# A graph-attention layer on eight cores: ScalarE's table load, the late chunks' splitting, two half sums and the norm check are moved

## The chip, the cores and the metric

One Trainium2 chip; the program runs on all 8 cores, each working on one of the eight graphs of the batch, with no exchange between them. The metric is the device time of the slowest core in microseconds, as the median of the runs.

## What is computed

```python
h = jnp.maximum(_layernorm(x, axis=-1), 0.0)              # x (8, 1500, 64)
feats   = einsum('bnf,hfo->bhno', h, kernel)              # 4 heads, 16 wide
f_self  = einsum('bnf,hfd->hbnd', h, attention_kernel)
f_other = einsum('bnf,hfd->hbdn', h, attention_kernel_2)
scores  = einsum('hbnd,hbdm->hbnm', f_self, f_other)
masked  = adj * scores                                    # adj (8, 1500, 1500)
masked  = where(masked >= 0, masked, 0.2 * masked) / 4
masked  = masked + where(adj == 0, -1e9, 0)
attn    = softmax(masked, axis=-1) * where(adj == 0, 0, 1)
node    = relu(einsum('bhnm,bhmo->bhno', attn, feats) + bias)
out     = x + concat_heads(node)
```

The adjacency is symmetric, with ones on its diagonal and about 0.5% of ones elsewhere.

## The kernel before

The 1500 nodes are 12 tiles of 125 rows or 3 chunks of 500 columns. A unit is one chunk c of destination nodes with one tile m of source nodes (36 units), and the 4 heads are taken as 2 pairs, so there are 72 steps. `step(i)` gives chunk, tile and pair. Sources stand on the partitions, so scores are (125 x 500) for each of two heads, one PSUM bank each.

A step i runs through four engines:

- TensorE, `first_scores(i)` (L1020, called **first(i)** below): two 64-row products of `other_k` with `self_4k`, that is 4 times the score; `start=True`.
- VectorE, `relu_mask(i)` (L812, **relu(i)**): max(4s, 0) plus the mask, in the banks. One instruction if the two banks are neighbours (L816), otherwise two (L822, "split").
- TensorE, `second_scores(i)` (L1036, **second(i)**): the same products with `self_k`, added into the banks; so the banks hold 5s or s, which is the leaky relu up to a factor.
- ScalarE, `exps(i)` (L663): two Exp of 125x500 into `probs`, a ring of 6 steps (`RING`).
- TensorE, `sum_half(u, half)` (L1040, **a half sum**): for 4 heads, probs x feats into the chunk's accumulator bank `acc`, half of the columns at a time. 72 half sums; with 16 features stands a column of ones that sums the denominators.

TensorE's order is written out at L1082: step i is second(i), first(i+2), any preparation that is listed for this step, and from step 2 on the half sum i-2. Steps 6, 8 and 10 do their preparation ahead of first(i+2). At the end of a chunk VectorE transposes the accumulator (`turn`, L828), behind relu(27) and relu(51), and once at the end; GpSimd finishes chunks 0 and 1 (`finish`), VectorE the last one (`end`).

PSUM has 8 banks. `acc` holds one, at a change of chunk two; the others go round among the scores, 7 at most times and 6 around a change. Which use takes which bank is worked out ahead of the program (`IN_ORDER`, `take`), and `bank_free` makes TensorE wait for the reader of the use before. TensorE's queue is in order: what waits holds up all behind it.

Prologue. The projections need more than fp16, so each is made as a high and a low fp16 part, four copies of which stand on the partitions. For chunk 0 they are the four "early" products (`make_early`, L959); ScalarE reads each (`read_high`), VectorE subtracts (`stack`, L792) into `self_k` and `other_k`, and makes `self_4k` from `self_k` (`early_times_4`, L797). Chunks 1 and 2 go another way: `make_hT`, `make_proj`, `make_feats` on TensorE at the steps of `PE_AT`; ScalarE copies the projection (L646, between the two exps of the step); GpSimd makes the high part (L509) and the low part (L512); SyncE spreads them with 8 DMAs a chunk (`spread`, L417) over `other_k` and `self_k`; GpSimd makes `self_4k` from that (L517). first(8) and first(16) wait for the spreads of `other_k`. GpSimd also makes the masks, one a unit (L525), from `adj_f`, which SyncE loads.

Table. ScalarE starts with the Sqrt table (for the first chunk's layernorm), reads hT (L626), then loads the Exp table (L697).

Check of the norms. GpSimd squares the high parts; at the very end TensorE sums them (`make_norm`, L979), ScalarE reads off how far they exceed a limit (`excess`, L652), TensorE turns it (`turn_top`, L993), and VectorE makes a flag (L858). Every engine loads the flag into a register (`by_flag`, L379) and branches over a second, general path, which is taken only for large inputs; here it is not. The branches are at L1098 (TensorE), L897 (VectorE), L717 (ScalarE) and L436 (SyncE); L85 is what closes the program on every engine.

## Time and profile before

| | us |
|---|---|
| median of 3 runs | 112.89 (112.31 to 115.08) |
| the profiled execution | 112.47 |
| its span on the slowest core (core 4) | 110.6 (cores: 109.7 to 110.6) |

Times within a view are us from the start of the span. The span runs from the first to the last instruction of a core; the rest of the 112.47 lies around it. In a timeline row stand start, duration, engine, line and operation, what it writes and reads, how many were merged, and in brackets for how long its engine idled before and what ended that. Two instructions of one engine overlap by some 0.1 us, so that the pitch is less than the duration. A q behind an engine's name is its sequencer: waits, branches, DMA issues.

### The profile page before, as it was taken

The page shows a single profiled execution, that of the slowest core. Times are in us where ns is not written, and L with a number is a line of the kernel's source. Part 1 is how long each engine was busy: PE and PEld are TensorE (multiplying, and loading weights), DVE is VectorE, ACT ScalarE, POOL GpSimd, SP SyncE. Part 2 cuts the span into 40 slices and gives each one's busy share as a digit, 9 for nine tenths or more (in the row PEclk, how much of TensorE's full clock was granted, in tenths as well). Part 3 has the DMA queues.
Part 4 walks back from the last instruction along what each step waited for, and adds up shares of the span by engine and source line. Part 5 has one row for each costly group of instructions (what it writes and reads, how often), then busy time and mean ns, then how long its engine had stood idle before and what let it go on. Part 6 is the DMA issues. An engine that isn't in the chain of part 4 may idle for free.

```text
span 110.6 us, 2592 instructions; the slowest of 8 cores (109.7 to 110.6 us)
## 1 busy us (share of the span) xinstructions
PE 97.3 (88%) x937; PEld 33.8 (31%) x937; DVE 95.0 (86%) x116; ACT 88.6 (80%) x174; POOL 65.7 (59%) x102
## 2 busy tenths in 40 slices
PE   5959888969999999999999999999999999998200
PEld 2334424323422333333333333333333333333000
DVE  3688999857869999999999999999999999991800
ACT  2449779987879999997899999999889999997200
POOL 6429919960899959989889999981993000000000
PEclk9999999999999999999999999999999999999975
DMA  2999970438334889736055000001001000000020
GB/s 85 213 283 298 321 259 34 99 89 249 130 93 109 230 275 336 263 110 266 0 142 234 0 0 0 6 0 47 3 6 47 0 0 6 0 0 0 3 59 6
DMA packets 4035, 11.90 MB, mean 108 GB/s; under 512 B 818, under 2 KB 2546, under 8 KB 4018
## 3 DMA queue, kind: packets, MB, share of 16 engines
q1 hardware_dynamic: 3714, 11.40, 33.5%
q10 hardware_dynamic: 304, 0.30, 1.1%
q8 instruction: 8, 0.13, 0.5%
q14 instruction: 9, 0.07, 0.2%
HBM read 10.27 MB, written 0.39 MB: 96 GB/s over the span
## 4 chain that ended last, share of the span: by engine, by line
PE 65%; DVE 9%; DMA 6%; ACT 5%; POOL 4%; issue 3%; SPq 2%; DVEq 0%
PE ring_ps L1016 32%; PE ring_ps L1055 31%; DMA other_k<-low 3%; POOL high L509 3%; DMA x_sb<-x 3%; DVE ring_ps L816 2%; SPq L417 2%; DVE self_k L792 1%; ACT L697 1%; ACT probs L669 1%; ACT proj_sb L646 1%; POOL low L512 1%; DVE turned L828 1%; PE ring_ps L965 1%; DVE other_k L792 1%
## 5 line engine op out<-in xcount | busy, mean ns | idle before, releaser
L669 ACT ACTIVATE probs<-ring_ps 125x500 f32<-125x500 f32 x142 | 76.0, 586 | 7.6 <-PE ring_ps L1016 3.9
L816 DVE SCALAR_TENSOR_TENSOR ring_ps<-ring_ps,mask 125x1000 f32<-125x1000 f32 x63 | 71.6, 1202 | 3.6 <-PE ring_ps L1016 2.0
L1055 PE MATMUL ring_ps<-probs,feats 125*32 125x256 f32 (+1 forms) x576 | 45.1, 386 | 0.5 <-ACT probs L669 0.2
L1016 PE MATMUL ring_ps<-self_k,other_k 64*125 64x500 f16 x144 | 30.6, 422 | 0.7 <-DVE ring_ps L816 0.7
L1016 PE MATMUL ring_ps<-self_4k,other_k 64*125 64x500 f16 x144 | 27.5, 377 | 1.6 <-DMA other_k<-low 0.7
L525 POOL TENSOR_SCALAR mask<-adj_f 125x500 bf16<-125x500 f32 x36 | 21.1, 608 | 2.0 <-DMA adj_f<-adj_t 1.3
L1055 PEld LDWEIGHTS ring_ps<-probs,feats 125*32 125x32 f32 x576 | 11.4, 108 | 25.1 <-issue 14.5
L1016 PEld LDWEIGHTS ring_ps<-self_k,other_k 64*125 64x125 f16 x144 | 9.5, 129 | 29.3 <-DVE ring_ps L816 24.4
L1016 PEld LDWEIGHTS ring_ps<-self_4k,other_k 64*125 64x125 f16 x144 | 10.8, 130 | 4.4 <-ACT probs L669 2.7
L822 DVE SCALAR_TENSOR_TENSOR ring_ps<-ring_ps,mask 125x500 f32<-125x500 f32 x18 | 11.4, 681 | 0.1
L509 POOL TENSOR_SCALAR high<-proj_sb 128x500 f16<-128x500 f32 x2 | 3.0, 1484 | 6.3 <-ACT proj_sb L646 6.3
L555 POOL TENSOR_TENSOR norm_sq<-clipped 128x500 bf16<-128x500 f16 x6 | 6.1, 1019 | 0.5
L571 POOL TENSOR_TENSOR rec<-den,minus_one 128x16 f32<-128x16 f32 x2 | 5.9, 2932 | 0.2
L1063 PE MATMUL ring_ps<-warm 128*128 128x512 bf16 x13 | 4.4, 514 | 1.2 <-DVE warm L861 1.2
L517 POOL TENSOR_SCALAR self_4k<-self_k 128x1000 f16<-128x1000 f16 x2 | 5.4, 2710 | 0.2
L828 DVE STREAM_TRANSPOSE turned<-ring_ps 128x512 f32<-128x512 f32 x3 | 2.1, 712 | 2.6 <-PE ring_ps L1055 2.6
L552 POOL TENSOR_SCALAR clipped<-high 128x500 f16<-128x500 f16 x6 | 3.6, 603 | 0.5
L962 PE MATMUL ring_ps<-hT,w_sb 128*128 128x500 f32 x8 | 3.6, 592 | 0.3 <-ACT hT L626 0.3
L687 ACT ACT_TABLE_LOAD x1 | 1.3, 1283 | 2.0 <-issue 2.0
L1063 PEld LDWEIGHTS ring_ps<-warm 128*128 128x128 bf16 x13 | 1.5, 126 | 3.6 <-issue 1.9
L477 POOL TENSOR_SCALAR w_kept<-w_sb 128x192 f32<-128x192 f32 x1 | 0.4, 415 | 3.7 <-DMA w_sb<-w 3.7
L749 DVE TENSOR_REDUCE sums<-x_sb 125x4 f32<-125x256 f32 x3 | 1.2, 413 | 1.4 <-DMA x_sb<-x 1.4
(100 smaller groups left out, 60.7 us busy)
## 6 DMA issues: line engine op xcount, KB each, us to landing
adj_f<-adj_t SPq DMA_DIRECT2D x9, 1000.0 KB, 6.8
x_sp<-x_spans SPq DMA_DIRECT2D x1, 384.0 KB, 13.7
x_sb<-x SPq DMA_DIRECT2D x1, 256.0 KB, 3.9
out<-res SPq DMA_DIRECT2D x2, 128.0 KB, 1.7
other_k<-high SPq DMA_DIRECT2D x4, 62.5 KB, 2.0
other_k<-low SPq DMA_DIRECT2D x4, 62.5 KB, 2.1
self_k<-high SPq DMA_DIRECT2D x4, 62.5 KB, 2.3
self_k<-low SPq DMA_DIRECT2D x4, 62.5 KB, 2.5
```

Of the source, the lines that this page charges most:

```text
L509: nc.gpsimd.tensor_scalar(high[:, BLOCKS + k - 1, :], proj_sb[:, k - 1, :], 1.0, None, ALU.mult)\
L517: nc.gpsimd.tensor_scalar(self_4k[:, k, :, :], self_k[:, k, :, :], 4.0, None, ALU.mult)\
L525: nc.gpsimd.tensor_scalar(mask[:, u, :], adj_f[0:P, g % ADJ_RING, CN * m:CN * m + CN], -1.0, MASK, ALU.add, ALU.mult).then_inc(mask_made, 1)
L552: nc.gpsimd.tensor_scalar(clipped[:, :], high[:, n, :], CLIP, -CLIP, ALU.min, ALU.max)\
L555: nc.gpsimd.tensor_tensor(norm_sq[:, n, :], clipped[:, :], clipped[:, :], ALU.mult)\
L571: nc.gpsimd.tensor_tensor(rec[:, c, :], den[:, c, :], minus_one[:, :], ALU.pow).then_inc(den_g, 1)
L669: nc.scalar.activation(probs[:, i % RING, hh, :], bank_of(("score", i, hh))[0:P, 0:CN], ACT.Exp, scale=EXP_SCALE).then_inc(exp_made, 1)
L816: ins = nc.vector.scalar_tensor_tensor(both, both, 0.0, mask[:, i // PAIRS, :].unsqueeze(1).to_broadcast([P, 2, CN]), ALU.max, ALU.add)
L822: ins = nc.vector.scalar_tensor_tensor(one, one, 0.0, mask[:, i // PAIRS, :], ALU.max, ALU.add)
L1016: ins = mm(bank_of(("score", i, hh))[0:P, 0:CN], other_k[rows(hh), m // JT, pr, tile(m % JT)], moving[rows(hh), c, pr, :], start=first, st ...
L1055: ins = mm(acc_of(c)[32 * h:32 * h + OC, part], feats[:, m, h, :], probs[:, (PAIRS * u + pr) % RING, hh, part], start=m == 0 and half == 0 ...
L1063: mm(acc_of(n % CHUNKS), warm[:, 0:128], warm[:, :], start=True, stop=True)
```

## The change

- ScalarE loads the Exp table ahead of `read_hT(0)` instead of behind it.
- Chunk 0: the SELF parts are stacked straight as `self_4k` (ScalarE scales the high part by `minus_4low`), and `self_k` is made from it by a multiplication with 0.25 behind relu(0) (`quarter_self`). VectorE's `norm_eps(2)` becomes an Identity of ScalarE.
- Chunks 1 and 2: ScalarE writes the high part from the bank, behind both exps of the step. The low part of chunk 1 is VectorE's, behind relu(2), from the bank; that of chunk 2 stays with GpSimd, behind mask 11, from a copy that ScalarE makes too. hT(2) and proj(2) move from steps 6 and 8 to 4 and 7, and all preparations stand behind first(i+2). They take the bank that the next score takes, where before they took one further on.
- Half sums: none at steps 4 and 7, two at steps 29 and 71. The transposes move from 27 and 51 to behind relu(29) and relu(52). `probs` has 8 steps.
- Norm and flag: `norm` on TensorE at step 52, its reader on ScalarE behind exps(53), `top` on TensorE at step 55, the flag on VectorE behind relu(57). By the bank plan `norm` takes bank 1, which score(55) takes next, and `top` bank 0, which score(58) takes next.
- `by_flag` stands ahead of the last work of ScalarE, VectorE and SyncE (there ahead of all stores). One warm-up product of TensorE less.

The diff, cut to its core ("..." where lines are left out):

```diff
...
 BANKS = 8
-RING = 6
+RING = 8
 GROUPS = UNITS // JT
...
-PE_AT = {0: ("proj", 1), 1: ("feats", 1), 6: ("hT", 2), 8: ("proj", 2), 10: ("feats", 2)}
-PE_EARLY = (6, 8, 10)
-LATE_PROJ_AT = 5
+PE_AT = {0: ("proj", 1), 1: ("feats", 1), 4: ("hT", 2), 7: ("proj", 2), 10: ("feats", 2), 52: ("norm",), 55: ("top",)}
+ACT_AT = {**{i: PE_AT[i] for i in (0, 1, 4, 7, 10)}, 53: ("norm",)}
+DVE_AT = {2: ("proj", 1), 57: ("top",)}
+NO_SUM, TWO_SUMS = (4, 7), (29, 71)
+LATE_PROJ_AT, LATE_TIMES_4_AT = 11, {13: 1, 19: 2}
 CHUNK_STEPS = STEPS // CHUNKS
-SUM_LAG, TURN_LAG = 2, 3
-WARM, WARM_HT = 13, 2
-FIRST_BANK = 5
-OTHER_BANK = {("hT", 0): 0, ("early", 0): 1, ("early", 1): 2, ("early", 2): 3, ("early", 3): 4, ("feats", 0): 7,
-              ("hT", 1): 4, ("proj", 1): 7, ("feats", 1): 7}
+WARM, WARM_HT = 12, 2
+FIRST_BANK = 1
+IN_FRONT = (("hT", 0), None, ("early", 0), ("early", 1), ("early", 2), ("early", 3), ("hT", 1))
+OTHER_BANK = {use: (FIRST_BANK + n) % (BANKS - 1) for n, use in enumerate(IN_FRONT)}
+OTHER_BANK.update({("feats", 0): BANKS - 1, ("proj", 1): BANKS - 1, ("feats", 1): BANKS - 1})
...
-        USES = [("hT", 0), ("hT", 1)] + [PE_AT[i] for i in sorted(PE_AT)] + [("norm",), ("top",)]
+        USES = [("hT", 0), ("hT", 1)] + [PE_AT[i] for i in sorted(PE_AT)]
+        def sums_at(i):
+            return 0 if i < 2 or i in NO_SUM else 2 if i in TWO_SUMS else 1
+        SUM_STEP = [i for i in range(STEPS + 8) for _ in range(sums_at(i))][:2 * UNITS]
+        FIRST_SUM = [SUM_STEP[CHUNK_STEPS * c] for c in range(CHUNKS)]
+        TURN_AT = {SUM_STEP[CHUNK_STEPS * (c + 1) - 1] + 2: c for c in range(CHUNKS - 1)}
...
             own = [PE_AT[i]] if i in PE_AT else []
-            IN_ORDER += own + later if i in PE_EARLY else later + own
-            if i % CHUNK_STEPS == SUM_LAG:
-                IN_ORDER.append(("acc", i // CHUNK_STEPS))
-            if i >= CHUNK_STEPS and i % CHUNK_STEPS == TURN_LAG:
-                IN_ORDER.append(("turned", i // CHUNK_STEPS - 1))
-        IN_ORDER += [("norm",), ("top",)]
+            IN_ORDER += later + own
+            if i in FIRST_SUM:
+                IN_ORDER.append(("acc", FIRST_SUM.index(i)))
+            if i in TURN_AT:
+                IN_ORDER.append(("turned", TURN_AT[i]))
...
             else:
-                take(use, OTHER_BANK.get(use, after(after(next_bank)) if use in PE_AT.values() else next_bank))
-                if use == ("norm",):
-                    next_bank = after(next_bank)
+                take(use, OTHER_BANK.get(use, next_bank))
...
             elif last[0] == "proj":
-                eng.wait_ge(proj_copied, last[1])
+                if last[1] == 1:
+                    eng.wait_ge(low_made[0], 1)
+                else:
+                    eng.wait_ge(proj_copied, 1)
             elif last[0] == "feats":
...
                 sp.dma_start(adj_f[:, g % ADJ_RING, :], adj_t[g]).then_inc(adj_loaded[g], 16)
+            go = by_flag(sp)
             sp.wait_ge(bias_loaded, 16)
...
                 store(sp, n)
-            go = by_flag(sp)
             all_stored(sp)
...
-            def part_proj(k):
-                pool.wait_ge(proj_copied, k)
-                nc.gpsimd.tensor_scalar(high[:, BLOCKS + k - 1, :], proj_sb[:, k - 1, :], 1.0, None, ALU.mult)\
-                  .then_inc(high_late[k - 1], 1)
-                pool.wait_ge(high_late[k - 1], 1)
-                nc.gpsimd.tensor_tensor(low[:, k - 1, :], proj_sb[:, k - 1, :], high[:, BLOCKS + k - 1, :],
-                                        ALU.subtract).then_inc(low_made[k - 1], 1)
+            def take_low_late():
+                pool.wait_ge(proj_copied, 1)
+                pool.wait_ge(high_late[1], 1)
+                nc.gpsimd.tensor_tensor(low[:, 1, :], proj_sb[:, :], high[:, BLOCKS + 1, :], ALU.subtract)\
+                  .then_inc(low_made[1], 1)
...
             make_mask(1)
+            rstd_of(2)
             make_mask(2)
-            part_proj(1)
-            rstd_of(2)
             make_mask(3)
...
                 if u == LATE_PROJ_AT:
-                    part_proj(2)
+                    take_low_late()
                 if u == 8:
...
                     make_limit()
-                if u == 10:
-                    late_times_4(1)
-                if u == 18:
-                    late_times_4(2)
+                if u in LATE_TIMES_4_AT:
+                    late_times_4(LATE_TIMES_4_AT[u])
                 if u >= 20 and done < SPLITS:
...
             def read_high(n, bank):
-                nc.scalar.activation(high[:, n, :], bank[:, 0:CN], ACT.Copy).then_inc(high_made, 1)
+                nc.scalar.activation(high[:, n, :], bank[:, 0:CN], ACT.Copy,
+                                     scale=minus_4low[:, :] if EARLY[n][0] == SELF else 1.0).then_inc(high_made, 1)
...
                 elif use[0] == "proj":
+                    k = use[1]
                     act.wait_ge(prep_made, made(use))
-                    nc.scalar.activation(proj_sb[:, use[1] - 1, :], bank_of(use)[:, 0:CN], ACT.Copy)\
-                      .then_inc(proj_copied, 1)
+                    nc.scalar.activation(high[:, BLOCKS + k - 1, :], bank_of(use)[:, 0:CN], ACT.Copy)\
+                      .then_inc(high_late[k - 1], 1)
+                    if k == 2:
+                        nc.scalar.activation(proj_sb[:, :], bank_of(use)[:, 0:CN], ACT.Copy).then_inc(proj_copied, 1)
                 elif use[0] == "norm":
...
-            def read_now(i):
-                if i in PE_AT:
-                    prepare(PE_AT[i])
             def exps(i):
...
             nc.scalar.activation(ident_16[:, :], ident[:, :], ACT.Copy).then_inc(ident_16_made, 1)
-            act.wait_ge(const_v, 3)
+            act.wait_ge(const_v, 4)
             nc.scalar.activation(take_off[:, :], ident[:, :], ACT.Copy, scale=minus_low[:, OTHER:OTHER + 1])\
...
             nc.scalar.activation(std[:, :], var_s[:, 0:JT], ACT.Sqrt, scale=1.0 / F, bias=eps[:, :]).then_inc(std_made, 1)
-            read_hT(0)
             act.wait_ge(table_primed, 1)
             nc.scalar.activation(primed[:, :], eps[0:1, :], ACT.Exp).then_inc(table_primed, 1)
+            read_hT(0)
             for n in range(len(EARLY)):
...
                 square_tile(2 * JT + n)
+            act.wait_ge(squares, JT)
+            nc.scalar.activation(var_e[:, 2 * JT:], var_s[:, 2 * JT:], ACT.Identity, scale=1.0 / F, bias=eps[:, :])\
+              .then_inc(var_late, 1)
             act.wait_ge(taken_off, 1)
...
                 exps(i)
-            prepare(("norm",))
+                if i in ACT_AT:
+                    prepare(ACT_AT[i])
+            go = by_flag(act)
             act.wait_ge(table_primed, 2)
...
             store(act, len(ENDS) - 1)
-            go = by_flag(act)
...
                 side, pr = EARLY[n]
-                dst = self_k if side == SELF else other_k
                 dve.wait_ge(high_made, n + 1)
-                nc.vector.scalar_tensor_tensor(dst[:, 0, pr, :], high[:, n, :], minus_low[:, side:side + 1],
-                                               bank_of(("early", n))[:, 0:CN], ALU.mult, ALU.add).then_inc(stacked, 1)
-            def early_times_4(pr):
+                if side == SELF:
+                    nc.vector.scalar_tensor_tensor(self_4k[:, 0, pr, :], bank_of(("early", n))[:, 0:CN], 4.0,
+                                                   high[:, n, :], ALU.mult, ALU.add).then_inc(stacked, 1)
+                else:
+                    nc.vector.scalar_tensor_tensor(other_k[:, 0, pr, :], high[:, n, :], minus_low[:, side:side + 1],
+                                                   bank_of(("early", n))[:, 0:CN], ALU.mult, ALU.add).then_inc(stacked, 1)
+            def quarter_self(pr):
                 dve.wait_ge(stacked, EARLY.index((SELF, pr)) + 1)
-                nc.vector.tensor_scalar(self_4k[:, 0, pr, :], self_k[:, 0, pr, :], 4.0, None, ALU.mult)\
-                  .then_inc(times_4, 1)
+                nc.vector.tensor_scalar(self_k[:, 0, pr, :], self_4k[:, 0, pr, :], 0.25, None, ALU.mult)\
+                  .then_inc(quartered, 1)
...
                                                    quarter[:, 3:4], ALU.mult, ALU.subtract).then_inc(const_v, 1)
+                dve.wait_ge(const_v, 2)
+                nc.vector.tensor_scalar(minus_4low[:, :], minus_low[:, SELF:SELF + 1], 4.0, None, ALU.mult)\
+                  .then_inc(const_v, 1)
+            def take_low(k):
+                dve.wait_ge(high_late[k - 1], 1)
+                nc.vector.tensor_tensor(low[:, k - 1, :], bank_of(("proj", k))[:, 0:CN], high[:, BLOCKS + k - 1, :],
+                                        ALU.subtract).then_inc(low_made[k - 1], 1)
...
             def prepare(use):
-                if use[0] == "top":
+                if use[0] == "proj":
+                    take_low(use[1])
+                elif use[0] == "top":
                     dve.wait_ge(prep_made, made(use))
...
             stack(1)
-            early_times_4(0)
             stack(2)
-            early_times_4(1)
-            norm_eps(2)
             for i in range(STEPS):
                 relu_mask(i)
-                if i >= CHUNK_STEPS and i % CHUNK_STEPS == TURN_LAG:
-                    turn(i // CHUNK_STEPS - 1)
+                if i == 0:
+                    quarter_self(0)
+                    quarter_self(1)
+                if i in TURN_AT:
+                    turn(TURN_AT[i])
+                if i in DVE_AT:
+                    prepare(DVE_AT[i])
+            go = by_flag(dve)
             turn(CHUNKS - 1)
...
             end("relu", 1)
-            prepare(("top",))
-            go = by_flag(dve)
...
                 pe.wait_ge(relu_v, i + 1)
+                if i < PAIRS:
+                    pe.wait_ge(quartered, i + 1)
                 scores(i, self_k, False).then_inc(second_s, 1)
...
             half = 0
-            for i in range(STEPS + 2):
+            for i in range(SUM_STEP[-1] + 1):
                 if i < STEPS:
                     second_scores(i)
-                if i in PE_EARLY:
-                    prepare(PE_AT[i])
                 if i + 2 < STEPS:
                     first_scores(i + 2)
-                if i in PE_AT and i not in PE_EARLY:
+                if i in PE_AT:
                     prepare(PE_AT[i])
-                if i >= 2:
+                while half < 2 * UNITS and SUM_STEP[half] == i:
                     sum_half(half // 2, half % 2)
                     half += 1
-            prepare(("norm",))
-            prepare(("top",))
             go = by_flag(pe)
...
...
```

## Rows read from the trace of the kernel before

**Rows 1.** The page: busy time of each engine; the clock granted in 40 slices.
```profile
PE 97.3 (88%) x937; PEld 33.8 (31%) x937; DVE 95.0 (86%) x116; ACT 88.6 (80%) x174; POOL 65.7 (59%) x102
...
PEclk9999999999999999999999999999999999999975
```

**Rows 2.** Timeline of TensorE around the first change of chunk: start us, us, line.
```profile
48.31 0.43 PE L1016 MATMUL ring_ps<-self_k,other_k 64*125 64x500 f16 x2
48.58 0.37 PE L1016 MATMUL ring_ps<-self_4k,other_k 64*125 64x500 f16 x2
48.88 0.64 PE L1055 MATMUL ring_ps<-probs,feats 125*32 125x256 f32 x8
49.45 0.42 PE L1016 MATMUL ring_ps<-self_k,other_k 64*125 64x500 f16 x2
49.99 0.42 PE L1016 MATMUL ring_ps<-self_4k,other_k 64*125 64x500 f16 x2
...
54.72 0.42 PE L1016 MATMUL ring_ps<-self_k,other_k 64*125 64x500 f16 x2
```

**Rows 3.** Timeline of VectorE: stacking, first relus, two stalls.
```profile
9.96 0.73 DVE L792 SCALAR_TENSOR_TENSOR self_k<-high,minus_low,ring_ps 128x500 f16<-128x500 f16 x1 [0.40 <-ACT high L633]
...
13.62 4.51 DVE L816 SCALAR_TENSOR_TENSOR ring_ps<-ring_ps,mask 125x1000 f32<-125x1000 f32 x4
...
24.58 2.35 DVE L816 SCALAR_TENSOR_TENSOR ring_ps<-ring_ps,mask 125x1000 f32<-125x1000 f32 x2 [1.12 <-PE ring_ps L1016]
...
31.31 6.74 DVE L816 SCALAR_TENSOR_TENSOR ring_ps<-ring_ps,mask 125x1000 f32<-125x1000 f32 x6 [1.28 <-POOL mask L525]
```

**Rows 4.** Timeline of ScalarE: read of hT, Exp table load, first instruction with it.
```profile
7.28 0.58 ACT L626 ACTIVATE hT<-ring_ps 64x500 f32<-64x500 f32 x1 [1.44 <-PE ring_ps L953]
7.87 1.28 ACT L697 ACT_TABLE_LOAD   x1
...
9.17 0.20 ACT L697 ACTIVATE primed<-eps 1x1 f32<-1x1 f32 x1
```

**Rows 5.** Timeline of TensorE in the prologue: second(0), first(8), second(12).
```profile
14.87 0.42 PE L1016 MATMUL ring_ps<-self_k,other_k 64*125 64x500 f16 x2 [0.49 <-DVE ring_ps L816]
...
24.11 0.43 PE L1016 MATMUL ring_ps<-self_4k,other_k 64*125 64x500 f16 x2 [0.72 <-DMA other_k<-low]
...
32.57 0.42 PE L1016 MATMUL ring_ps<-self_k,other_k 64*125 64x500 f16 x2 [0.22 <-DVE ring_ps L816]
```

**Rows 6.** The chain that ended last: high part on GpSimd, landing of a spread.
```profile
16.74 1.50 POOL high L509
...
20.21 3.77 DMA other_k<-low
```

**Rows 7.** Timeline of the end, all engines.
```profile
100.27 0.42 PE L1016 MATMUL ring_ps<-self_k,other_k 64*125 64x500 f16 x2
...
100.74 1.07 ACT L675 ACTIVATE probs<-ring_ps 125x512 f32<-125x512 f32 x2
...
102.32 0.42 PE L988 MATMUL ring_ps<-norm_sq,head_ones 128*32 128x500 bf16 x4
...
102.59 0.72 DVE L828 STREAM_TRANSPOSE turned<-ring_ps 128x512 f32<-128x512 f32 x1 [2.58 <-PE ring_ps L1055]
...
102.99 0.68 ACT L652 ACTIVATE excess<-ring_ps,minus_safe 128x500 bf16<-128x500 f32 x1 [1.18 <-PE ring_ps L990]
...
103.90 0.19 PE L995 MATMUL ring_ps<-one,top 128*1 128x1 f32 x2 [0.96 <-ACT excess L652]
...
105.08 0.14 DVE L858 TENSOR_SCALAR flag<-ring_ps 1x1 int32<-1x1 f32 x1
```

**Rows 8.** Single lines: TensorE's branch, VectorE's branch, VectorE's drain (min/median/max ns, start).
```profile
L1098 PEldq COMPARE_BRANCH  x1: 4164/4164/4164, 106.1 to 106.1; - x1
...
L897 DVEq COMPARE_BRANCH  x1: 72/72/72, 106.1 to 106.1; - x1
...
L85 DVEq DRAIN  x1: 64/64/64, 109.0 to 109.0; - x1
```

36 lines of the change are left out of this document (19 added, 17 removed).

## The prediction

> **What bounds the kernel now.** I read the page's busy row, then a whole step on TensorE's timeline, then the waits that lengthen single steps, and last the instructions behind the last useful one. TensorE is busy 97.3 us of 110.6 and VectorE 95.0 [rows 1]. Step i is: second(i), the 64x500 products that add self_k; first(i+2); one half sum. From 48.31 to 49.45 this takes 1.14, made of 0.27, 0.30 and 0.57 [rows 2]; the other half is 0.02 cheaper, so the pitch is 1.125. VectorE's relu pitch is (6.74 - 1.20)/5 = 1.11 [rows 3], ScalarE's exps start 0.47 behind second(i) and go at 1.07 - 0.59 = 0.48 each, 0.96 a step [rows 7]. So in the steady stretch TensorE sets the time with VectorE right beside it, nothing lost there is won back, and a gain must come from single waits. Second(0) is at 14.87 and second(12) at 32.57 [rows 5]: 17.7 where twelve pitches are 13.5, so 4.2 is lost in the prologue. The first change of chunk takes 5.27 for four steps (49.45 to 54.72) [rows 2], 0.77 too much; the second, with the same pattern, I take at 0.7. Second(71) is at 100.27, the last transpose at 102.59, the flag at 105.08 [rows 7]. Then TensorE's branch over the unused general path lasts 4.16, from 106.1 to 110.3, and the span ends at 110.6, 0.3 later; VectorE branches at 106.1 and drains at 109.0 [rows 8]. This tail of 8.0 behind the transpose is the one place where time is plainly to be had.
>
> **Prologue.** The Exp load costs 1.28 and ends before VectorE's stacking begins [rows 4]. Ahead of the first read it runs from 5.85 to 7.13, beside VectorE and the transposes; the read is due at 7.28, so it costs 0 to 0.1, and ScalarE's first high part comes a little earlier. VectorE loses two times-4 operations and var_e ahead of relu(0). stack(0) starts about 9.8, stack(1) 10.6, stack(2) 11.45 (it waits for ScalarE's third high part), pitch 0.65 from [rows 3], so relu(0) starts at 12.1 instead of 13.62. But the two quarterings, about 0.55 each, follow it, and relu(1) starts at 14.3 against 14.7. Second(0) comes when TensorE is done with hT(1), 14.3, a gain of 0.55 on [rows 5].
> Most of that goes again. ScalarE now writes the high part straight from the bank at 15.85 to 16.45, where GpSimd took 1.50 from 16.74 [rows 6], so the spreads start 1.8 earlier. The low part is VectorE's behind relu(2): start 16.55, priced like the stack row, 0.73, since no row shows this subtraction and the stack reads and writes the same kinds of tile (bounds 0.6 and GpSimd's 1.50 for the high part). feats(1) shares the bank and so waits for it until 17.3: second(2) comes at 17.9 instead of 17.3, and second(3) at 19.0 as before. hT(2) no longer waits for GpSimd, but takes the bank that first(7) wants, and ScalarE reads it only after both exps(4): first(7) at 22.25, 0.9 late. The last low spread is issued about 18.4; with the 3.77 that it took before [rows 6] it lands at 22.2, ahead of first(8) at 23.4, so the DMA wait of 24.11 [rows 5] is gone. proj(2) at step 7 blocks first(10) until ScalarE has made two reads, 26.85, 1.3 late. The mask wait of 1.28 at 31.31 [rows 3] goes too, since GpSimd is rid of both high parts. Steps 4 and 7 carry no sum. I arrive at second(12) = 31.7 to 31.8: **-0.8**. The bounds are 0 (two bank waits as long as the old stalls) and -3.0 (both hidden, 0.9 and 1.3).
>
> **First change of chunk.** Scores have six banks instead of seven for three steps. Then first(i+2) waits for both exps of step i-1: 49.99 instead of 49.72 [rows 2]. The new order keeps two such waits, hides VectorE's 0.72 transpose behind step 29, and pays a second half sum there, 0.45 to 0.57. Four steps come to about 5.65 instead of 5.27: **+0.4**. The other moved sum stands in step 71, where TensorE waits anyway for the last exps, which end 1.5 behind second(71) [rows 7], so it costs 0 to 0.3; I take **+0.05**. Had that wait not been, it would cost 0.45. Two steps more than before have split relus behind step 57, and split steps come in pairs: one instruction more a step, bounded by the 0.09 that relus overlap (1.20 - 1.11) [rows 3], against TensorE's 0.015 of room: **+0.05**.
>
> **Norm and flag in steps 52 to 57.** Here I see the loss.
> Step 52: first(54) waits 0.3 for exps(51), the norm then for the bank of score(52), and costs 0.45 (seven products, four side by side from 102.32 [rows 7], so two passes of 0.21): about 1.0 over the pitch, with VectorE's transpose hidden under it.
> Step 53: the norm takes bank 1, and score(55) takes the same bank next. first(55) is issued right behind second(53), at T + 0.26, but the norm's reader stands on ScalarE behind exps(53). Those start at T + 0.47 and take 0.96; the reader starts at T + 1.43, and from 102.99 to 103.90 is 0.91 from its start to TensorE's next product [rows 7]. So first(55) goes at T + 2.3. The half sum of step 53 and second(54) stand behind it in TensorE's queue, though both could run, and relu(55) waits too. Second(54) is at T + 3.25, 2.1 over the pitch.
> Step 55: six banks once more, 0.3, and top with its small product, 0.1.
> Step 56: score(58) takes top's bank, which is free when VectorE has made the flag behind relu(57). relu(57) starts 0.47 behind first(57) [rows 3, 5], takes 1.2, the flag 0.14: first(58) is 0.5 to 0.6 late.
> Together 1.0 + 2.1 + 0.4 + 0.6 = 4.1, less the 0.7 that this change of chunk cost before: **+3.4**. Below, if ScalarE's reader came right behind exps(52), 2.0 of it would go; above, 0.5 more if these waits throw ScalarE late as well. The norm's inputs are no limit: GpSimd makes them ahead of its finish(1), which waits for the second transpose, made in this very step.
>
> **Tail.** Every engine loads the flag before its last work: SyncE, ahead of the stores, then holds two stores back until step 57, which are needed only at the end; ScalarE and VectorE have it while they wait for the last sums. TensorE loads it behind its last sum, 0.5 ahead of the transpose; from the flag made (105.22) to the branch (106.1) is 0.9, so its branch runs from transpose + 0.4 to + 4.6. VectorE's last output is made 2.6 behind the transpose [rows 7]; its branch follows at once, and its drain 2.9 later if the gap from 106.1 to 109.0 [rows 8] belongs to the branch: transpose + 5.5, end + 5.8 instead of + 8.0. SyncE's wait for the last store ends earlier than that. **-2.2**. If VectorE's gap did not move with its branch, TensorE's would end it at + 4.9: -3.1.
> The Trainium skill, Runtime: NRT & Kernel Launch, section Instruction fetch mechanics, says that a taken branch whose target lies beyond the fetched pages waits for a DMA fetch of the target; by that rule VectorE's gap does belong to its branch and the tail gives 2.2, without it 3.1. The trace shows 4.16 inside TensorE's branch and, for VectorE, a 0.07 branch with an unlabelled gap behind it.
>
> **Sum.** -0.8 + 0.4 + 0.05 + 0.05 + 3.4 - 2.2 = +0.9 on the profiled execution, 112.5 (span 110.6): 113.4. The median of the runs is 0.4 above it, so 113.8.
>
> **Rivals.**
> A, the other side: the norm does not hold first(55), because ScalarE's reader is done before T + 0.3. Then 2.1 goes from step 53, the sum is -1.2, and the time 111.7 at the median. It decides from 0.9 of the 2.1 hidden. For it speaks only that ScalarE has 0.16 spare per step, against it the order in its queue. 0.10.
> B: the prologue's bank waits at first(7) and first(10) are hidden, 0.9 and 1.3: 111.6. VectorE idles there in my walk, and ScalarE's order speaks against it. 0.08.
> C: TensorE's branch stays the end, for its fetch takes longer when made alone or waits for the others' drains. The tail then gives nothing: 116.0. For it: only one execution of this branch, 4.16, stands in the row. 0.07.
> D: the clock falls. It is granted at 90% or more in 38 of the 40 slices and lower in the last two [rows 1], where TensorE has no product left; step 53 leaves it idle for 2 us amid work. If it fell all the same, a few steps at 1.2 GHz would double TensorE's 1.1 each: about 117. 0.05.
> E: a table switch that costs more than its load. The row has 1.28 and the next activation right behind it [rows 4]; twice that would put the first read at 8.5 instead of 7.28, and everything 1.2 later: 115.0. 0.03.
> The Trainium skill, ScalarE: Activation LUTs, section What ACT_TABLE_LOAD costs, gives 2.66 for a switch, a drain included, which by an estimate from it is rival E. The trace does not agree: 1.28.
> F: the tail gives 3.1, VectorE's gap being none of its branch: 112.9. 0.08.
> The forecast itself: 0.59, its own range 113.0 to 114.8.
>
> **How the numbers follow.** 2% (2.3 us) is about what a measurement of this kernel can tell from no change. Faster by that, under 110.6, needs A and B together or more: 0.04. Slower, over 115.15: C, D, half of E and what lies above the forecast's own range: 0.16. Within: 0.80. The range takes in A, B, E and F and leaves out C and D: 111.6 to 115.4.
>
> **What would show it.** Right: a wait of about 2 us of TensorE on ScalarE's excess before first(55), one of about 0.6 on the flag, second(0) near 14.3, second(12) near 31.8, relu(0) near 12.1, VectorE's drain the last one and behind TensorE's. Wrong: first(55) less than 1 us late, second(12) outside 31 to 32.6, a branch of TensorE that still ends 7 us behind the transpose, or a granted clock under 1.00 between 77 and 90.

## The result and the profile after

The median went from 112.95 us (10 runs) to **114.34 us** (10 runs, 113.83 to 114.87), a ratio of **1.0173 [1.0127, 1.022]**: slower, by about 1.7%, and the interval reaches just past 2%. Here and below a ratio leaves out the executions that ran in a state of lower clock, so it is not the ratio of the medians: without them it is 112.4 before and 114.4 after, 1.95 us more. The prediction was 113.8, in a range of 111.6 to 115.4.

The profiled execution took 113.67 us, its slowest core 111.9 against 110.6 before. The cores' spans and mean granted clocks:

```profile
core 0: 110.8 us, clock 0.989
core 1: 110.2 us, clock 0.991
core 2: 111.5 us, clock 0.973
core 3: 111.9 us, clock 0.976
core 4: 110.5 us, clock 0.987
core 5: 109.8 us, clock 0.988
core 6: 111.6 us, clock 0.977
core 7: 111.8 us, clock 0.976
```

Four cores lie at 109.8 to 110.8 with a clock near 0.99, the other four at 111.5 to 111.9 with 0.975. The page of core 3 shows where the clock was lost (rows 1 had nothing below 9 ahead of the last two slices):

```profile
PE 97.3 (87%) x936; PEld 33.7 (30%) x936; DVE 95.2 (85%) x119; ACT 88.9 (79%) x176; POOL 62.1 (55%) x101
...
PEclk9999999999999999999999999999976999999996
```

The engines' busy times are those of [rows 1] to within 0.4 us, GpSimd's apart, which gave the high parts away. So the change is one of waits (and, on four cores, of the clock). The way from second(0) to second(71), cut into pieces by the starts of the second products on TensorE's timeline, says where they are. After has two columns, one for the cores that kept the clock (core 4) and one for those that did not (core 3):

| us | before, core 4 | after, core 4 | after, core 3 |
|---|---|---|---|
| start to second(0) | 14.87 | 13.82 | 14.23 |
| second(0) to second(12) | 17.70 | 17.26 | 17.27 |
| second(12) to second(51) | 44.65 | 44.97 | 44.97 |
| second(51) to second(58) | 8.52 | 11.84 | 12.97 |
| second(58) to second(71) | 14.53 | 14.40 | 14.40 |
| second(71) to the end | 10.37 | 8.26 | 8.03 |

Core 4 is at the high end of before between second(0) and second(12): three of the eight cores stand at 17.0 there and five at 17.5 to 17.7. The table's largest difference rests before on these rows of core 4, second(51) and second(58):

```profile
77.22 0.42 PE L1016 MATMUL ring_ps<-self_k,other_k 64*125 64x500 f16 x2
...
85.74 0.42 PE L1016 MATMUL ring_ps<-self_k,other_k 64*125 64x500 f16 x2
```

**Prologue**, TensorE of core 3: second(0), the wait of feats(1) for the low part, first(7), first(8), first(10), second(12), to be read beside [rows 5]:

```profile
14.23 0.43 PE L1043 MATMUL ring_ps<-self_k,other_k 64*125 64x500 f16 x2
...
17.13 0.24 PE L1001 MATMUL ring_ps<-w_high,hT_late 128*125 128x64 f16 x1 [0.91 <-DVE low L830]
...
22.05 0.42 PE L1043 MATMUL ring_ps<-self_4k,other_k 64*125 64x500 f16 x2 [0.75 <-ACT hT_late L641]
...
23.23 0.37 PE L1043 MATMUL ring_ps<-self_4k,other_k 64*125 64x500 f16 x2
...
26.63 0.42 PE L1043 MATMUL ring_ps<-self_4k,other_k 64*125 64x500 f16 x2 [1.03 <-ACT proj_sb L663]
...
31.50 0.42 PE L1043 MATMUL ring_ps<-self_k,other_k 64*125 64x500 f16 x2
```

First(8) has no wait left, where [rows 5] had 0.72 on the spread, and the masks hold nobody up any more. In their place stand the three bank waits: 0.91, 0.75, 1.03. VectorE of the same core, with relu(0), both quarterings (13.22 to 14.02, 0.80) and the low part:

```profile
12.12 1.20 DVE L839 SCALAR_TENSOR_TENSOR ring_ps<-ring_ps,mask 125x1000 f32<-125x1000 f32 x1
13.22 0.70 DVE L811 TENSOR_SCALAR self_k<-self_4k 128x500 f16<-128x500 f16 x2
14.02 2.31 DVE L839 SCALAR_TENSOR_TENSOR ring_ps<-ring_ps,mask 125x1000 f32<-125x1000 f32 x2
16.40 0.68 DVE L830 TENSOR_TENSOR low<-ring_ps,high 128x500 f16<-128x500 f32 x1
```

ScalarE: the table load is done before the read of hT is due (7.28 in [rows 4], 7.29 here):

```profile
5.87 1.28 ACT L706 ACT_TABLE_LOAD   x1
...
7.29 0.58 ACT L638 ACTIVATE hT<-ring_ps 64x500 f32<-64x500 f32 x1
```

**Steps 52 to 57**, TensorE of core 3. The rows are second(52), the norm, second(53), first(55), second(54), second(55), second(56), first(58), second(57):

```profile
77.60 0.42 PE L1043 MATMUL ring_ps<-self_k,other_k 64*125 64x500 f16 x2
...
78.71 0.40 PE L1015 MATMUL ring_ps<-norm_sq,head_ones 128*32 128x500 bf16 x4
...
79.65 0.42 PE L1043 MATMUL ring_ps<-self_k,other_k 64*125 64x500 f16 x2
81.90 0.42 PE L1043 MATMUL ring_ps<-self_4k,other_k 64*125 64x500 f16 x2 [1.82 <-ACT excess L668]
...
82.96 0.68 PE L1043 MATMUL ring_ps<-self_k,other_k 64*125 64x500 f16 x2
...
84.95 0.67 PE L1043 MATMUL ring_ps<-self_k,other_k 64*125 64x500 f16 x2
...
86.56 0.42 PE L1043 MATMUL ring_ps<-self_k,other_k 64*125 64x500 f16 x2
87.40 0.42 PE L1043 MATMUL ring_ps<-self_4k,other_k 64*125 64x500 f16 x2 [0.42 <-DVE flag L883]
...
88.30 0.43 PE L1043 MATMUL ring_ps<-self_k,other_k 64*125 64x500 f16 x2
```

First(55) starts 2.25 behind second(53), and TensorE idles for 1.82 of it. What it waits for, on ScalarE, stands behind exps(53):

```profile
80.12 1.07 ACT L681 ACTIVATE probs<-ring_ps 125x500 f32<-125x500 f32 x2 [0.98 <-PE ring_ps L1043]
81.07 0.68 ACT L668 ACTIVATE excess<-ring_ps,minus_safe 128x500 bf16<-128x500 f32 x1
```

The 0.68 and 0.67 of second(54) and second(55) are the same products as the 0.42 of the others. Windows of core 3 (the window, its length, busy time and count of PE, PEld, DVE, ACT and POOL, the granted clock, the DMA share and GB/s):

```profile
82.00:83.00 1.00, 1.00 (x12) 0.23 (x12) 0.63 (x1) 0.00 (x0) 0.91 (x2) 0.81 0.00 0
...
85.00:86.00 1.00, 1.00 (x11) 0.26 (x8) 0.30 (x1) 0.33 (x1) 0.00 (x0) 0.50 0.00 0
```

TensorE ran at 1.2 GHz instead of 2.4 for 3.4 us, from 82.6 on, once. Cores 2, 6 and 7 show the same, from 81.6 to 82.7 on; cores 0, 1, 4 and 5 stay at full clock there. The profile is one execution of twelve on record; in each of them two to six cores have a mean clock below 0.98, and the slowest core is always one of these (0.960 to 0.976). On core 4 the same steps read:

```profile
79.23 0.42 PE L1043 MATMUL ring_ps<-self_k,other_k 64*125 64x500 f16 x2
81.47 0.42 PE L1043 MATMUL ring_ps<-self_4k,other_k 64*125 64x500 f16 x2 [1.82 <-ACT excess L668]
...
82.39 0.42 PE L1043 MATMUL ring_ps<-self_k,other_k 64*125 64x500 f16 x2
```

The wait is the same 1.82 on both; the low clock adds 12.97 - 11.84 = 1.1.

**Tail.** The last transpose and the store, then single lines (min/median/max ns, start): the branches of TensorE and VectorE, the drains.

```profile
106.21 0.72 DVE L851 STREAM_TRANSPOSE turned<-ring_ps 128x512 f32<-128x512 f32 x1 [2.46 <-PE ring_ps L1083]
...
108.59 0.33 SPq L398 DMA_DIRECT2D out<-res  x1
```

```profile
L1122 PEldq COMPARE_BRANCH  x1: 3644/3644/3644, 106.4 to 106.4; - x1
...
L923 DVEq COMPARE_BRANCH  x1: 72/72/72, 108.4 to 108.4; - x1
...
L87 PEldq DRAIN  x1: 38/38/38, 110.1 to 110.1; - x1
L87 DVEq DRAIN  x1: 27/27/27, 111.3 to 111.3; - x1
L87 SPq DRAIN  x1: 7/7/7, 111.6 to 111.6; - x1
```

TensorE's branch lies beside VectorE's last work. From the transpose to the end of the span it is 5.7 instead of the 8.0 of [rows 7, 8]. VectorE's branch stands at 108.4, and 2.9 behind it comes its drain, as in [rows 8].

### The profile page after: what moved, and what is told of

Read it like the earlier page. It is cut to its first block, busy times and chain, and to the rows that moved or that the text cites. A ratio compares the mean times of both kernels' runs of the same rounds, so it can differ in the third digit from the quotient of the medians.

```text
span 111.9 us, 2596 instructions; the slowest of 8 cores (109.8 to 111.9 us)
## 1 busy us (share of the span) xinstructions
PE 97.3 (87%) x936; PEld 33.7 (30%) x936; DVE 95.2 (85%) x119; ACT 88.9 (79%) x176; POOL 62.1 (55%) x101
## 4 chain that ended last, share of the span: by engine, by line
PE 74%; ACT 12%; DVE 5%; issue 3%; DMA 3%; ACTq 0%
PE ring_ps L1043 35%; PE ring_ps L1083 35%; ACT probs L681 4%; DMA x_sb<-x 3%; ACT high L645 2%; ACT L706 1%; PE ring_ps L988 1%; ACT hT_late L641 1%; PE ring_ps L999 1%; PE ring_ps L1001 1%; DVE turned L851 1%; ACT squared L691 1%; DVE low L830 1%; ACT excess L668 1%; ACT high L660 1%
## 5 line engine op out<-in xcount | busy, mean ns | idle before, releaser
L839 DVE SCALAR_TENSOR_TENSOR ring_ps<-ring_ps,mask 125x1000 f32<-125x1000 f32 x61 | 69.9, 1202 | 6.5 <-PE ring_ps L1043 6.3
L1043 PE MATMUL ring_ps<-self_k,other_k 64*125 64x500 f16 x144 | 31.1, 429 | 0.0
L1083 PEld LDWEIGHTS ring_ps<-probs,feats 125*32 125x32 f32 x576 | 12.0, 108 | 23.7 <-issue 13.7
L845 DVE SCALAR_TENSOR_TENSOR ring_ps<-ring_ps,mask 125x500 f32<-125x500 f32 x22 | 13.8, 680 | 0.5 <-PE ring_ps L1043 0.5
L583 POOL TENSOR_SCALAR den<-turned 128x16 f32<-128x16 f32 x2 | 0.5, 259 | 5.6 <-DVE turned L851 5.5
L527 POOL TENSOR_TENSOR low<-proj_sb,high 128x500 f16<-128x500 f32 x1 | 1.1, 1138 | 3.6 <-ACT proj_sb L663 3.6
L645 ACT ACTIVATE high<-ring_ps,minus_4low 128x500 f16<-128x500 f32 x2 | 1.4, 679 | 1.3 <-PE ring_ps L988 1.3
```

The lines of the kernel that those rows point to most:

```text
L645: nc.scalar.activation(high[:, n, :], bank[:, 0:CN], ACT.Copy, scale=minus_4low[:, :] if EARLY[n][0] == SELF else 1.0).then_inc(high_made, 1)
L839: ins = nc.vector.scalar_tensor_tensor(both, both, 0.0, mask[:, i // PAIRS, :].unsqueeze(1).to_broadcast([P, 2, CN]), ALU.max, ALU.add)
L845: ins = nc.vector.scalar_tensor_tensor(one, one, 0.0, mask[:, i // PAIRS, :], ALU.max, ALU.add)
L1043: ins = mm(bank_of(("score", i, hh))[0:P, 0:CN], other_k[rows(hh), m // JT, pr, tile(m % JT)], moving[rows(hh), c, pr, :], start=first, st ...
L1083: ins = mm(acc_of(c)[32 * h:32 * h + OC, part], feats[:, m, h, :], probs[:, (PAIRS * u + pr) % RING, hh, part], start=m == 0 and half == 0 ...
```

## The experiments

The theory on trial: the time goes in steps 52 to 57, by the order of the queues (the norm's bank is the one first(55) wants, and its reader stands a step late on ScalarE), and the low clock follows from TensorE's idleness in that wait. Its rivals are that norm and flag cost this wherever and however they are read, and that the loss sits elsewhere or in the clock by itself. Each expectation names what would tell them apart.

All runs are compared with the kernel before on the same chip. Three chips served: before had 112.0 us beside e1 to e4, 111.84 beside e5 to e8, and 112.07 beside e9 and e10. Where two runs stand beside different chips, the ratios are compared and not the times. The pieces of the way are read from one execution of each, and nearly all of its cores agree on them within 0.1 us unless a spread is given.

### e1: the norm's reader one step earlier

```diff
-ACT_AT = {**{i: PE_AT[i] for i in (0, 1, 4, 7, 10)}, 53: ("norm",)}
+ACT_AT = {**{i: PE_AT[i] for i in (0, 1, 4, 7, 10)}, 52: ("norm",)}
```

> The changed kernel with one edit: ScalarE reads the norm behind exps(52) instead of exps(53). Theory S (the wait of first(55) for ScalarE's read is the loss, and the low clock on four of the eight cores follows from TensorE's idle time there): second(54) comes 1.2 to 1.5 us behind second(53) instead of 3.16 to 3.31, the granted clock stays full on all cores, the slowest core gains 1.9 to 3.2 us: 111.2 to 112.4. Rival R (the loss lies in the six banks, the transpose and the second use of the bank around step 53, whoever reads the norm): second(54) stays over 2.6 us behind second(53) and the time at 113.5 or more. Rival K (the low clock has a cause of its own, such as the norm's seven products): the wait goes but the clock still falls to half for some 3 us on some cores, 112.4 to 113.

111.48 us, ratio 0.9962 [0.9939, 0.9985]. TensorE, core 1: second(53), first(55), second(54):

```profile
80.33 0.42 PE L1043 MATMUL ring_ps<-self_k,other_k 64*125 64x500 f16 x2
80.86 0.42 PE L1043 MATMUL ring_ps<-self_4k,other_k 64*125 64x500 f16 x2
...
81.78 0.42 PE L1043 MATMUL ring_ps<-self_k,other_k 64*125 64x500 f16 x2
```

First(55) comes 0.53 behind second(53) instead of 2.25. Second(51) to second(58) is 10.12 on all eight cores, 1.72 less than at full clock after and 2.85 less than core 3, and no core shows the low clock ahead of its last product. One number in one table is thus worth 2.1% of the time (1.0173 to 0.9962), more than the whole change lost, and the order in ScalarE's queue is shown to be the cause.

### e2: the flag one step earlier as well

```diff
-DVE_AT = {2: ("proj", 1), 57: ("top",)}
+DVE_AT = {2: ("proj", 1), 56: ("top",)}
```

> As e1_reader_52, and VectorE makes the flag behind relu(56) instead of relu(57). Theory S (first(58) waits for the flag by 0.6 us, as it waits for the top): another 0.5 to 0.6 us below e1_reader_52, and second(57) 1.1 to 1.2 behind second(56) instead of 1.74. Rival R: no difference to e1_reader_52, because the wait of first(58) hides one that comes behind it.

110.66 us, ratio 0.9881 [0.9839, 0.9923]. Second(56) and first(58) of core 5:

```profile
83.99 0.42 PE L1043 MATMUL ring_ps<-self_k,other_k 64*125 64x500 f16 x2
84.25 0.37 PE L1043 MATMUL ring_ps<-self_4k,other_k 64*125 64x500 f16 x2
```

0.26 apart and no wait, where after has 0.84. Second(51) to second(58) falls from 10.12 to 9.50, by the 0.6 that was expected.

### e3: norm and flag back at the end

The whole fourth item of the change undone, with the loads of the flag: `norm` and `top` go behind the last sum, their readers and `by_flag` behind the last work of their engines.

```diff
-PE_AT = {0: ("proj", 1), 1: ("feats", 1), 4: ("hT", 2), 7: ("proj", 2), 10: ("feats", 2), 52: ("norm",), 55: ("top",)}
+PE_AT = {0: ("proj", 1), 1: ("feats", 1), 4: ("hT", 2), 7: ("proj", 2), 10: ("feats", 2)}
...
+            prepare(("norm",))
+            prepare(("top",))
             go = by_flag(pe)
```

> The changed kernel with the norm, its reader, top, the flag and the loads of the flag put back to the end, as before; all else as changed. Theory S (the norm in the middle costs 3.4 us and more through the clock, and the early flag gives 2.3 at the end): tail of 8.0 us again from the last transpose to the end of the span, second(58) about 3.4 us earlier, no low clock before the end, so 1.1 to 2.4 us faster than the changed kernel and 0 to 0.5 below the kernel before: 112.0 to 113.2. Rival T (the early flag gives nothing and the prologue pays for all): 110.5 to 111.5.

111.61 us, ratio 0.9969 [0.9927, 1.0011]: below the times that were expected, by up to 0.4, as was the kernel before on this chip. Second(51) to second(58) is 8.58, that of before, and second(71) to the end is 10.0 to 10.5, that of before too. Norm and flag early therefore cost 11.84 - 8.58 = 3.3 at full clock and 4.4 on a core at the low one, and give 2.4 at the end (medians of the cores, 10.3 and 7.95).

### e4: TensorE's branch held until VectorE's output is made

```diff
+            pe.wait_ge(out_v, 2)
             go = by_flag(pe)
```

> The changed kernel with one wait more: TensorE loads the flag only when VectorE has made the last output, so its branch comes as late as before. Theory S (the tail of before was TensorE's branch over the unused path, which the early flag lets it do while VectorE still works): TensorE's branch of 3.3 to 4.3 us ends last, the tail grows from 5.7 to about 7.9 us, the time by 2.0 to 2.4: 116.2 to 116.8. Rival V (the tail shrank because the stores or the other engines' ends come earlier): no change, 114.3.

116.03 us, ratio 1.0358 [1.0314, 1.0402]: 0.2 below the times that were expected. Single lines of core 4:

```profile
L87 DVEq DRAIN  x1: 61/61/61, 112.1 to 112.1; - x1
...
L87 PEldq DRAIN  x1: 73/73/73, 114.4 to 114.4; - x1
...
L1123 PEldq COMPARE_BRANCH  x1: 4004/4004/4004, 110.3 to 110.3; - x1
```

Second(71) to the end is 9.6 to 10.2 instead of 7.8 to 8.3. TensorE's branch lasts 3.4 to 4.0 on the eight cores; after it is 3.3 to 3.8, and before, where all engines branch within a microsecond, 3.8 to 4.3. So its length hardly moves, and it is where it stands that decides: the tail's gain is shown to be the branch moved under VectorE's last work. In this execution seven of eight cores had the low clock from step 53 on (three for twice as long, 6.8 us), though the program is that of after up to there. Whether a core falls varies from one execution to the next.

### e5: on e2, ScalarE's reads of steps 4, 7 and 10 between the exps

```diff
                                              scale=EXP_SCALE).then_inc(exp_made, 1)
+                        if hh == 0 and i in (4, 7, 10):
+                            prepare(ACT_AT[i])
```

> e2_reader_52_flag_56, and ScalarE makes its reads of steps 4, 7 and 10 (hT(2), proj(2), feats(2)) between the two exps of the step, as before, instead of behind both. Theory S (first(7) and first(10) wait for these reads, 0.9 and 1.3 us): first(7) and first(10) come 0.5 us earlier each, second(12) 0.7 to 0.9 earlier behind second(0), 16.4 to 16.6 instead of 17.25, the time 0.7 to 0.9 below e2. Rival W (the second exp, then later, holds up the scores two steps on by as much): second(12) moves by less than 0.3 and the time with it.

110.36 us, ratio 0.9857 [0.9768, 0.9947]; the interval overlaps that of e2, but the trace is plain. First(7) and first(10) of core 7:

```profile
21.84 0.42 PE L1045 MATMUL ring_ps<-self_4k,other_k 64*125 64x500 f16 x2 [0.32 <-ACT hT_late L641]
...
26.20 0.42 PE L1045 MATMUL ring_ps<-self_4k,other_k 64*125 64x500 f16 x2 [0.80 <-ACT proj_sb L663]
```

Second(0) to second(12) is 16.61 instead of 17.26, on all cores, and the rest is as in e2. The gain of 0.65 is just short of the 0.7 to 0.9 that was expected. The bank waits at first(7) and first(10) are real, and 0.65 of them is the place of a read in ScalarE's order.

### e6: on e2, the half sums back in their steps

```diff
-NO_SUM, TWO_SUMS = (4, 7), (29, 71)
+NO_SUM, TWO_SUMS = (), ()
```

> e2_reader_52_flag_56 with the half sums put back: one in each step from step 2 on, none left out at 4 and 7, none doubled at 29 and 71; the transposes go back to behind relu(27) and relu(51) with them, and three more steps have split relus. Theory S (at steps 4 and 7 a sum would lie beside TensorE's wait for ScalarE, so moving it gives nothing there, and at 29 it costs 0.45): second(12) as in e2 within 0.2, four steps at the first change of chunk 4.8 us instead of 5.6, the time 0.2 to 0.5 below e2. Rival M (the moved sums pay in the prologue): second(12) 0.4 to 0.9 later behind second(0), the time 0 to 0.5 above e2.

109.9 us, ratio 0.9856 [0.9774, 0.9937]; the interval overlaps that of e2 here too. The edit also takes the transposes back to relu(27) and relu(51), and with them the steps whose relus are split. Second(0) to second(12) stays 17.26: to leave two sums out of the prologue had brought nothing, since they fit into the waits of TensorE that stand there (at first(7) 0.18 is left of 0.75, at first(10) 0.48 of 1.03). Second(12) to second(51) falls from 44.97 to 44.29 (before: 44.65); from there to second(58) it is 9.58 instead of 9.50. The whole way from second(0) to second(71) falls by 0.54, a little more than was expected.

### e7: on e2, the Exp table again behind the read of hT

```diff
+            read_hT(0)
             act.wait_ge(table_primed, 1)
             nc.scalar.activation(primed[:, :], eps[0:1, :], ACT.Exp).then_inc(table_primed, 1)
-            read_hT(0)
```

> e2_reader_52_flag_56 with the Exp table loaded behind the first read of hT again. Theory S (the load of 1.28 us was hidden but for ScalarE's first high part, and the second high part, which waits for TensorE's product, sets the stack): relu(0) within 0.2 us of where it is, the time as e2 within 0.2. Rival P (the load was on the path of the prologue): relu(0) and the time 0.5 to 1.3 us later than in e2.

110.6 us, ratio 0.9909 [0.987, 0.9949], within e2's interval. Second(0) starts at 13.7 to 14.5, median 14.0, in e2 at 13.6 to 14.5, median 14.1. The first item of the change, the table load, is worth nothing measurable; that second(0) comes 0.65 earlier than before (medians of the cores, 14.7 and 14.1) is left to the rest of the prologue; VectorE's two operations less ahead of relu(0) are the likely reason, which was not tried alone.

### e8: on the changed kernel, step 53's half sum ahead of first(55)

```diff
+                if i == 53:
+                    sum_half(half // 2, half % 2)
+                    half += 1
                 if i + 2 < STEPS:
```

> The changed kernel with one edit: at step 53 TensorE does its half sum ahead of first(55), that is inside the wait for ScalarE's read of the norm instead of behind it; the reader stays behind exps(53). Theory S (the wait of 2.1 us is idle time in front of runnable work): second(54) 2.6 instead of 3.16 us behind second(53) where the clock is full, so 0.5 to 0.6 us; and if the low clock on some cores comes of TensorE's idle time, fewer cores show it, another 0 to 1.3 us: the time 0.5 to 1.9 below the changed kernel. Rival K (the low clock comes of something else in these steps): as many cores at half clock as in the changed kernel, 3 to 7 of 8.

112.52 us, ratio 1.0059 [1.0031, 1.0088]. TensorE, core 3, where second(53) started at 79.31: the half sum, first(55):

```profile
79.66 0.64 PE L1083 MATMUL ring_ps<-probs,feats 125*32 125x256 f32 x8
81.55 0.42 PE L1043 MATMUL ring_ps<-self_4k,other_k 64*125 64x500 f16 x2 [1.25 <-ACT excess L668]
```

First(55) is as late as after, 2.24 behind second(53), but TensorE idles for 1.25 instead of 1.82, and only one core of eight (core 7) shows the low clock. Second(54) follows 2.50 behind second(53) instead of 3.16, but second(57) comes 0.28 later behind second(56), so the second(51) to second(58) way is 11.45, just 0.39 less than after at full clock. The ratio fell by 1.1%, 1.3 us. Most of the difference is clock: seven cores kept it, and core 7 lost 0.6 by it (12.08) and not 1.1. It is the slowest core of this execution all the same.

### e9: all four: reader at 52, flag at 56, reads between the exps, sums back

```diff
-ACT_AT = {**{i: PE_AT[i] for i in (0, 1, 4, 7, 10)}, 53: ("norm",)}
-DVE_AT = {2: ("proj", 1), 57: ("top",)}
-NO_SUM, TWO_SUMS = (4, 7), (29, 71)
+ACT_AT = {**{i: PE_AT[i] for i in (0, 1, 4, 7, 10)}, 52: ("norm",)}
+DVE_AT = {2: ("proj", 1), 56: ("top",)}
+NO_SUM, TWO_SUMS = (), ()
...
+                        if hh == 0 and i in (4, 7, 10):
+                            prepare(ACT_AT[i])
```

> The changed kernel with the four edits that helped alone: reader of the norm behind exps(52), flag behind relu(56), ScalarE's reads of steps 4, 7, 10 between the exps, half sums one a step. Theory S (they act at different waits, but the two of the prologue share one: with ScalarE's reads earlier, a sum at steps 4 and 7 is less well hidden): second(12) 16.6 to 16.9 behind second(0), second(32) 22.1 to 22.6 behind second(0), the time 0.5 to 1.0 below e2_reader_52_flag_56, 0.976 to 0.981 of the kernel before. Rival W (the gains of the prologue do not add at all): 0.984 to 0.986.

109.65 us, ratio **0.9755 [0.9699, 0.9812]**. (For second(32) the expectation says behind second(0) where second(12) was meant; it came 22.85 behind second(12), a little above what was expected.) Second(0) to second(12) is 16.77 on six cores and 17.09 on two, 0.16 more than in e5 at best: with the reads earlier there is less of a wait for the two sums to fit into. To second(51) 44.25 to 44.30, to second(58) 9.58 to 9.63, to second(71) 14.53; the end 7.8 to 8.2 behind it. No core shows the low clock ahead of its last product.

### e10: e9 with the norm at step 62, away from the change of chunk

```diff
-PE_AT = {0: ("proj", 1), 1: ("feats", 1), 4: ("hT", 2), 7: ("proj", 2), 10: ("feats", 2), 52: ("norm",), 55: ("top",)}
-ACT_AT = {**{i: PE_AT[i] for i in (0, 1, 4, 7, 10)}, 52: ("norm",)}
-DVE_AT = {2: ("proj", 1), 56: ("top",)}
+PE_AT = {0: ("proj", 1), 1: ("feats", 1), 4: ("hT", 2), 7: ("proj", 2), 10: ("feats", 2), 62: ("norm",), 65: ("top",)}
+ACT_AT = {**{i: PE_AT[i] for i in (0, 1, 4, 7, 10)}, 62: ("norm",)}
+DVE_AT = {2: ("proj", 1), 66: ("top",)}
```

> As e9_all_four, with norm and reader at step 62, top at 65 and the flag behind relu(66), away from the change of chunk. Theory S (the rest of the norm's cost is its own 0.45 us of TensorE and the waits of the two next uses of its banks, wherever it stands): second(71) within 0.3 us of e9_all_four. Rival X (norm and change of chunk get in each other's way in steps 52 to 54): 0.5 to 1.0 us earlier.

109.47 us, ratio 0.9767 [0.9721, 0.9814]: the same as e9. From step 51 to 58 it is 8.67 to 8.72, 0.9 less, and from there to 71 15.44, 0.9 more; second(0) to second(71) is 85.18 in both (in e9 on six cores of eight). The norm's first score behind it still waits 0.29 for the reader:

```profile
91.10 0.42 PE L1045 MATMUL ring_ps<-self_4k,other_k 64*125 64x500 f16 x2 [0.29 <-ACT excess L668]
```

So 0.9 us is what norm and flag cost in the steady stretch when read at once, and they cost it at the change of chunk or away from it, which speaks against rival X; 2.3 of the 3.3 were the order (11.84 to 9.50 in e2).

**The clock, over all runs.** In the profiled executions the length of the wait before first(55) and the low clock ahead of the last product go together. With a wait of 1.82 (after, e4) 11 of 16 cores have the low clock, with 1.25 (e8) 1 of 8, and with waits of 0.5 or less in these steps (before and the other eight) none of 72. The prologue's waits of about 1.0 lowered it on no core. Over all executions on record only the mean clock of each core is known. It is below 0.98 on 50 of the 96 cores of after, on 8 of 80 in e8, and on 8 of 344 in e1, e2, e5, e6, e7, e9 and e10, never on more than one core of an execution (before, e3 and e4 are left out, since their longer tail lowers the mean). So a core can lose clock without this wait too, but rarely; with it, the slowest of eight had lost some in every execution.

## Why the prediction was right, and where not

Right, with its size:

- **The steps 52 to 57, +3.4.** At full clock 11.84 - 8.52 = +3.3. The four terms 1.0, 2.1, 0.4 and 0.6 came as 0.9, 2.0, 0.4 and 0.6 (steps 52, 53, 55 and 56 of core 4 less the pitch). First(55) was walked to T + 2.3 and came at 2.25, second(54) to T + 3.25 and came 3.16 behind second(53); the flag's lateness of 0.5 to 0.6 was 1.74 - 1.125 = 0.6. So rival A falls. e1 and e2 take the order's share of it away, e3 the whole. With the reader behind exps(52), 2.0 was to go, and 1.7 went (e1).
- **The tail, -2.2.** Before 10.0 to 10.5 from second(71) to the end, after 7.8 to 8.3; between the medians -2.3. VectorE's gap of 2.9 moved with its branch (108.4 to 111.3), which refutes F. The Trainium skill, Runtime: NRT & Kernel Launch, section Instruction fetch mechanics, has a taken branch wait for the fetch of a far target; the trace agrees here in its waits, with 3.6 us in TensorE's branch and 2.9 behind VectorE's, though no row shows the fetch itself. C falls too: TensorE drains at 110.1, 1.2 ahead of VectorE. e4 adds that a branch made late does cost its time again.
- **The prologue, -0.8.** Second(12) is at 30.8 to 31.6 on the cores, median 31.35, before at 31.6 to 32.6, median 32.1: -0.75. Of that, 0.65 stands ahead of second(0), where 0.55 was walked. Both gains given back at first(7) and first(10) are there: they stand 1.18 and 1.45 behind second(5) and second(8) where a free one stands 0.27 behind, so 0.9 and 1.2 late where 0.9 and 1.3 was walked, and B falls.
- **The first change of chunk, +0.4.** 44.97 - 44.65 = +0.3; the four steps from second(29) on took 5.60, where 5.65 was walked.
- E falls too: the load took 1.28 again, and the next activation stands right behind it. Of the 2.66 for a switch that the Trainium skill gives, ScalarE: Activation LUTs, section What ACT_TABLE_LOAD costs, the load's own 1.28 is here, and the drain's 1.38 is not.

Wrong:

- **Rival D, "the clock falls ... a few steps at 1.2 GHz ... about 117. 0.05."** This is the step that failed. The text saw TensorE idle for 2 us amid work, and let the trace of before, which has no such wait, speak for a clock that stays; it had itself named a granted clock under 1.00 between 77 and 90 as a sign of being wrong, and that sign came. The clock fell on four of eight cores, for 3.4 us, and since the metric is the slowest core, four are as good as all. But as the low clock covered only some two steps, it cost 1.1 us and not 3 to 4. As a term of the sum it should have been +1.1, and likely; as a rival with the price of 117 it was too dear and too rare.
- **That the number is near is in part luck.** The measured pieces add up to -0.75 + 0.3 + 3.3 - 0.1 - 2.3 = +0.45 at full clock and +1.55 at the low one, where +0.9 was given; the slowest cores differ by 111.9 - 110.6 = +1.3. So errors of 0.45 on the one side stand against the missing 1.1 on the other. The 1.95 us behind the ratio are about twice the forecast +0.9; 113.8 lies within 0.5 of 114.34 also because it starts from the median of 112.9 and not from 112.4. What the last 0.4 of the 1.95 is, the two profiles do not show.
- **The small terms.** Between second(58) and second(71), where the split relus were put at +0.05, it is -0.1 (14.53 to 14.40). The moved sum at step 71, put at +0.05 as well, cost that at most: the last transpose stands 2.37 behind second(71) and before 2.32.
- **"SyncE's wait for the last store ends earlier than that."** SyncE ends last, with its drain at 111.6, 0.3 behind VectorE's: the last store, ScalarE's, was issued at 108.85 and landed 2.3 later. The end is at + 5.7, where + 5.8 was walked.
- **The quarterings, "about 0.55 each"**, took 0.80 together, so relu(1) began at 14.02 and not 14.3; second(0) did not gain by it, since TensorE was held by hT(1).

The prediction priced the other order (2.0 less with the reader behind exps(52)), but did not say that the change would then be a gain. e1 and e2 show that it is: the same move is +1.7% with the reader at 53 and the flag at 57, and -1.2% with both one step earlier.

## What to carry to other kernels

When a use is slipped into a ring of banks, its reader should stand in its engine's queue ahead of the work that the next use of that bank feeds; one step later costs everything behind it in the in-order queue, here 1.7 us (e1) for a read of 0.7. A branch over unused code is paid where it stands: decide it while another engine still has several us of work. And price a wait of TensorE of some 2 us twice, once as time (here 2.0) and once as clock (here 1.1), on the slowest core.

## What was not expected of the hardware

- After one wait of 1.82 us amid dense work TensorE's granted clock was halved for 3.4 us, on four cores of eight (in e4's execution on seven, for up to 6.8); with the idle part cut to 1.25 us (e8) on one; with waits of 0.5 or less there (e1, e2, e9) on none. Cores with the same program and the same wait differed; why is open.
- A branch over the unused path took 3.3 to 4.3 us on TensorE on every core of every run, and on VectorE 0.07, with 2.8 to 3.6 from there to its drain.
- The halved clock hit e8's core 7 only later, at 83.6, behind a second wait of 0.33; whether the two waits add up was not tried.
